# Cross-attention on one core: masks moved to VectorE, low parts of values and of the next stage's weights moved to GpSimd

**Profiler page.** One profiled execution on the slowest core, in us unless ns is written; L12 is line 12 of the kernel. 1 busy time (PEld: TensorE's weight loads), 2 busy tenths in 40 slices (PEclk: granted clock), 3 DMA queues, 4 the chain that ended last, 5 costly groups with the idle time before them and its releaser, 6 DMA issues. The chain is left out here.

```text
span 749.6 us, 11830 instructions
## 1 busy us (share of the span) xinstructions
PE 667.1 (89%) x3742; PEld 546.1 (73%) x3742; DVE 514.1 (69%) x805; ACT 406.3 (54%) x686; POOL 424.9 (57%) x275
## 2 busy tenths in 40 slices
PE   5779999999958978889898599999979899989997
PEld 4569989989947866767676467777757687567776
DVE  4846766766755766767666629999976925678765
ACT  3356766676556538767767555444424434344452
POOL 3368869859742416655557336667637866433431
PEclk9989999999987997999999989999989999899999
DMA  5686557657632400000000021111101135366732
GB/s 171 195 289 214 229 214 240 243 203 237 215 111 78 176 21 1 2 1 2 0 0 1 10 73 42 42 56 42 42 29 42 43 113 193 122 208 192 228 108 70
DMA packets 33463, 84.28 MB, mean 112 GB/s; under 512 B 5136, under 2 KB 12880, under 8 KB 33424
## 3 DMA queue, kind: packets, MB, share of 16 engines
q1 hardware_dynamic: 33424, 83.78, 33.5%
HBM read 82.45 MB, written 1.31 MB: 112 GB/s over the span
## 5 line engine op out<-in xcount | busy, mean ns | idle before, releaser
L781 POOL TENSOR_TENSOR xa_probs<-xa_probs,xa_mask 128x512 f32<-128x512 f32 x64 | 90.6, 1436 | 56.3 <-ACT xa_probs L530 50.1
L1484 POOL TENSOR_TENSOR ff_G<-ff_G,ff_gate 128x1024 f32 (+1 forms) x32 | 81.9, 2558 | 67.5 <-ACT ff_gate L1616 67.5
L1181 POOL TENSOR_TENSOR sa_p_lo<-sa_probs,sa_p_hi 128x512 fp32r<-128x512 f32 x64 | 82.2, 1287 | 49.9 <-ACT sa_p_hi L1211 49.0
L640 DVE TENSOR_TENSOR xa_pT_lo<-xa_psP,xa_pT_hi 128x512 fp32r<-128x512 f32 x64 | 41.2, 685 | 51.7 <-ACT xa_pT_hi L538 51.7
L2052 POOL TENSOR_TENSOR ff_d_lo<-ff_d_raw,ff_d_hi 128x256 fp32r<-128x256 f32 x32 | 33.3, 1042 | 64.3 <-ACT ff_d_hi L2033 64.3
L786 POOL TENSOR_TENSOR xa_vals_lo<-xa_vals_raw,xa_vals_hi 128x1024 fp32r<-128x1024 f32 x24 | 61.0, 2543 | 10.7 <-ACT xa_vals_hi L520 10.7
L1611 ACT ACTIVATE ff_G<-ff_psU,ff_bup 128x1024 f32 (+1 forms) x32 | 35.8, 1118 | 55.8 <-PE ff_psU L1690 55.7
L1616 ACT ACTIVATE ff_gate<-ff_psG,ff_bgate 128x1024 f32<-128x1024 f32 x32 | 35.8, 1118 | 51.0 <-PE ff_psG L1690 50.9
L538 ACT ACTIVATE xa_pT_hi<-xa_psP 128x512 fp32r<-128x512 f32 x64 | 34.7, 596 | 51.3 <-PE xa_psP L837 51.3
L1997 DVE TENSOR_TENSOR ff_h_lo<-ff_G,ff_h_hi 128x1024 fp32r<-128x1024 f32 x32 | 42.2, 1320 | 27.5 <-ACT ff_h_hi L2036 26.6
L1649 POOL TENSOR_TENSOR ff_w_lo<-ff_w_raw,ff_w_hi 128x512 fp32r<-128x512 f32 x32 | 51.5, 1610 | 12.6 <-ACT ff_w_hi L1607 12.6
(11 more groups left out here) (289 smaller groups left out, 1839.1 us busy)
## 6 DMA issues: line engine op xcount, KB each, us to landing
xa_keysT_raw<-in_ctxT SPq DMA_DIRECT2D x32, 512.0 KB, 3.5
xa_mask<-in_mask SPq DMA_DIRECT2D x32, 512.0 KB, 4.3
xa_vals_raw<-in_ctx_ SPq DMA_DIRECT2D x32, 512.0 KB, 3.6
ff_scores<-fs_scratch SPq DMA_DIRECT2D x64, 256.0 KB, 3.3
ff_w_raw<-in_up_gate SPq DMA_DIRECT2D x32, 256.0 KB, 2.6
ff_d_raw<-in_down SPq DMA_DIRECT2D x32, 128.0 KB, 2.9
X<-in_x SPq DMA_DIRECT2D x4, 256.0 KB, 4.0
out<-X SPq DMA_DIRECT2D x8, 128.0 KB, 1.8
```

The costliest lines, as they stand in the source:

```text
L781: nc.gpsimd.tensor_tensor(probs[:, j % 2, q, :], probs[:, j % 2, q, :], mask[:, j % 2, q, :], ALU.mult).then_inc(masked, 1)
L1181: nc.gpsimd.tensor_tensor(p_lo[:, r], probs[:, r], p_hi[:, r].bitcast(F32), ALU.subtract).then_inc(plo_done, 1)
L1484: return nc.gpsimd.tensor_tensor(row(c), row(c), gate[:, s], ALU.mult)
```

**Starting point.**

| | before |
|---|---|
| median of 3 runs | 748.53 us (745.6 to 753.15) |
| the profiled execution: its time, its span | 751.69 us, 749.6 us |
| busy over the span: TensorE, VectorE, ScalarE, GpSimd | 667.1, 514.1, 406.3, 424.9 us |
| from 112 to 131 us (19.00 us), in turn 2: TensorE, VectorE, ScalarE, GpSimd | 19.00, 12.20, 12.53, 19.00 us |
| from 206 to 225 us (19.00 us), where the last turn begins: the same | 11.20, 11.00, 10.56, 9.35 us |
| mean granted clock in these two stretches | 1.00, 0.86 |
| mask product on GpSimd (L781) | 64 times, 1436 ns each |
| low values on GpSimd (L786) | 24 times, 2543 ns each |

**Task.**

```python
def xattn(q1, key, value, weights, bias, drop_mask):      # 4 batches, 256 queries, 4096 keys, D = 256
    scores = jnp.einsum('bqd,bkd->bqk', q1, key) / 0.72
    attn = jax.nn.softmax(scores, axis=-1) * drop_mask
    o = jnp.einsum('bqk,bkd->bqd', attn, value) + bias
    return jnp.einsum('bqd,de->bqe', o, weights)

x = x + xattn(layernorm(x), ctx, ctx, xattn_weights, xattn_bias, mask)   # mask: (4, 256, 4096)
x = x + self_attention(layernorm(x), Wq, Wk, Wv, Wout, bout)
x = x + routed_ffn(layernorm(x), ...)
```

**Change tried.** In every turn VectorE multiplies the masks, and GpSimd only takes low values, now in the last turn too. In the scoring turns VectorE masks block 0 after the low parts of the finished outputs and ahead of its first score copies, block 1 after the update, and block j+1 in block j, between the low parts of the next keys and the score copies. In the last turn it masks block 0 first, block 1 after the normalization, and block j+2 in block j. The low part of self-attention's projection weights (128x1536) moves from VectorE's turn 1, block 5, to GpSimd's.

```diff
--- before.py
+++ after.py
@@ -640,13 +640,12 @@
                     nc.vector.tensor_tensor(pT_lo[:, j % 2, :, cols], psP[j % 2][q][:].rearrange("p (c q) -> p c q", c=KC),
                                             pT_hi[:, j % 2, :, cols].bitcast(F32), ALU.subtract).then_inc(plo_done, 1)
 
-            def split_values(b, j):
-
-                dve.wait_ge(vhi_done, blocks(b, j))
-
-                dve.wait_ge(vlo_done, blocks(b, j - 1))
-                nc.vector.tensor_tensor(vals_lo[:, j % 2], vals_raw[:, j % 2], vals_hi[:, j % 2].bitcast(F32),
-                                        ALU.subtract).then_inc(vlo_done, 1)
+            def apply_mask(b, j):
+                dve.wait_ge(mask_in[j % 2], slot_loads(b, j))
+                for q in range(NQ):
+                    dve.wait_ge(exp_done, tiles(b, j, q))
+                    nc.vector.tensor_tensor(probs[:, j % 2, q, :], probs[:, j % 2, q, :], mask[:, j % 2, q, :],
+                                            ALU.mult).then_inc(masked, 1)
 
             def save_scores(b, j):
 
@@ -696,8 +695,9 @@
                     split_queries(0)
                     split_keys(0, 1)
                 if not scoring:
-                    split_values(i - 1, 0)
+                    apply_mask(i - 1, 0)
                     prep.layernorm(dve, 0)
+                    apply_mask(i - 1, 1)
                 for j in range(NJ):
                     if finishing and j == 0:
                         split_outputs(i - 2)
@@ -706,6 +706,10 @@
                     if scoring:
                         if 0 < j < NJ - 1:
                             split_keys(i, j + 1)
+                        if weighing and j == 0:
+                            apply_mask(i - 1, 0)
+                        if weighing and 0 < j < NJ - 1:
+                            apply_mask(i - 1, j + 1)
                         save_scores(i, j)
                     elif j > 0:
                         prepare(j, 0)
@@ -713,11 +717,13 @@
                         split_probs(i - 1, 0)
                         if finishing:
                             update(i - 2)
+                        if scoring:
+                            apply_mask(i - 1, 1)
                     if not scoring:
                         if j == 0:
                             prepare(j, 0)
-                        if j + 1 < NJ:
-                            split_values(i - 1, j + 1)
+                        if j + 2 < NJ:
+                            apply_mask(i - 1, j + 2)
                         prepare(j, 1)
                     if first and 1 <= j < B:
 
@@ -730,10 +736,6 @@
                     if isinstance(i, int) and i == 1 and j == 3:
                         dve.wait_ge(whi_done, 1)
                         nc.vector.tensor_tensor(w_lo[:], w_raw[:], w_hi[:].bitcast(F32), ALU.subtract).then_inc(wlo_done, 1)
-                    if isinstance(i, int) and i == 1 and j == 5:
-                        dve.wait_ge(wqkvhi_done, 1)
-                        nc.vector.tensor_tensor(prep.w_lo[:], wqkv_raw[:], prep.w_hi[:].bitcast(F32), ALU.subtract
-                                                ).then_inc(prep.wlo_done, 1)
                     if weighing and j == NJ - 2:
                         row_sums(i - 1)
                     if more and j == NJ - 2:
@@ -774,13 +776,6 @@
 
         @block.gpsimd
         def _(pool):
-            def apply_mask(b, j):
-                pool.wait_ge(mask_in[j % 2], slot_loads(b, j))
-                for q in range(NQ):
-                    pool.wait_ge(exp_done, tiles(b, j, q))
-                    nc.gpsimd.tensor_tensor(probs[:, j % 2, q, :], probs[:, j % 2, q, :], mask[:, j % 2, q, :],
-                                            ALU.mult).then_inc(masked, 1)
-
             def split_values(b, j):
                 pool.wait_ge(vhi_done, blocks(b, j))
                 nc.gpsimd.tensor_tensor(vals_lo[:, j % 2], vals_raw[:, j % 2],
@@ -803,11 +798,13 @@
             def turn(i, scoring, weighing, finishing, more):
                 if weighing:
                     for j in range(NJ):
-                        apply_mask(i - 1, j)
-                        if scoring:
-                            split_values(i - 1, j)
+                        split_values(i - 1, j)
                         if j == 1:
                             add_bias(i - 1)
+                        if j == 5 and isinstance(i, int) and i == 1:
+                            pool.wait_ge(wqkvhi_done, 1)
+                            nc.gpsimd.tensor_tensor(prep.w_lo[:], wqkv_raw[:], prep.w_hi[:].bitcast(F32), ALU.subtract
+                                                    ).then_inc(prep.wlo_done, 1)
                         if j == 2 and isinstance(i, int) and i == 1:
                             pool.wait_ge(prep.pick_in, 16)
                             source = prep.pick[:].rearrange("p (g a) -> p g a", a=1).to_broadcast([P, prep.PAIRS, P])
```

**Outcome.** New time over old: 1.0327, so slower.

| | before | changed |
|---|---|---|
| median | 748.12 us (10 runs) | 770.17 us (10 runs, 765.59 to 774.43) |
| ratio, 95% interval | | 1.0327 (1.0285 to 1.037) |
| span of the profiled execution | 749.6 us | 773.8 us |
| busy: TensorE, VectorE, ScalarE, GpSimd | 667.1, 514.1, 406.3, 424.9 us | 677.9, 590.4, 408.1, 360.0 us |

The ratio is over fast executions alone, and the kernel before also had slow ones, the profiled one (751.69 us) among them, so it is not the quotient of the two medians. The change costs about 22 us. The page of the changed kernel first: the groups of the masks, now on VectorE, and of GpSimd's low values (busy us, mean ns of one | idle before).

A forecast was written before the change was run, and what follows sets the result against it. The prediction took TensorE to set the pace of steady blocks, so only turn starts and the last turn change: +2.6 - 0.7 - 2 - 1 = about -1 us, from 748.5 to 747.4 us, range 742 to 752.

The forecast's parts named there:

- TensorE sets the pace, so taking masks off GpSimd gives nothing in steady blocks: Steady cross-attention blocks: transposes wait only 0.7 us in all for masks from 65 to 185 us, so no time is removed.
- A block's pair of masks costs VectorE 1.4 us, so it works 5.7 of the 6.54 us that a block takes: Steady blocks: two masks of about 0.7 us raise VectorE's work from 4.3 to 5.7 us, still within 6.54.
- The other side: Strongest way to end slower: VectorE passes 6.54 us, 24 blocks lose 0.4 us each, 757 us; slower by over 1% 0.09.
- The starts of turns 2 and 3 cost 1.3 us each, since VectorE masks behind the output low parts: Block 0 of turns 2 and 3: the weighing waits some 1.3 us longer, 2.6 us for the two turns.
- Turn 1 gives 0.7 us back: Start of turn 1: no output parts stand in front of the masks, and quicker masks save 0.7 us.
- In the last turn the projection comes 2 us sooner: Last turn: output low parts start about 217.6 instead of 219.52, so projection, update and all behind come 2 us sooner.
- The 1 us more that was hoped for there: Later in the last turn: VectorE no longer waits for ScalarE's high values, worth 0 to 2 us, counted as 1.

**Why the prediction was wrong: a mask beside GpSimd's subtraction.**

The prediction was 747.4 us (742 to 752), with 79% on a change within 1%. Measured were 770.17 us against 748.12, ratio 1.0327 (1.0285 to 1.037).

**The main cause.** The change moved the mask products, two per block, from GpSimd to VectorE, and left GpSimd the subtractions that make the low parts of the values. In the changed kernel VectorE's first mask product of a block, which reads two SBUF tensors, starts about 0.15 us after GpSimd's subtraction of 2.5 us, and waits for its end (the lockout). A pair of masks takes 3.49 us where it takes 1.28 without GpSimd. That fills VectorE, so that VectorE and not TensorE sets the steady block: 6.97 us in place of 6.54, about 5 us over the 12 steady blocks. The larger part, nearly 16 us, comes at the turn starts and beside the weights' low part (3.87 us on GpSimd), where TensorE waited up to 3.17 us at a time for a mask. With GpSimd's subtractions cut to 16 of 1024 columns, and VectorE's program untouched, the kernel took 745.01 us (ratio 0.9984, 0.9956 to 1.0012): 25.2 us less, which is all of the loss. With all the work kept and the subtraction merely held back until the masks were done, it took 754.05 us, and the three scoring turns (the part of the kernel that scores one batch while it weighs another) 173.3 us in place of 193.9 (171.4 before the change). With the subtraction done twice it took 811.24 us, in one run. That it is a wait for the end and not a shared bandwidth shows in where the masks end: begun 0.16, 0.95 and 1.31 us into a subtraction (at 73.18, 112.78 and 119.73 us), each ended 0.55 us behind that subtraction's end, where a mask alone takes 0.68.

This is what the Trainium skill, SBUF — State Buffer, section "SBUF: two separate sides", says of the port pair that VectorE and GpSimd share: "an exclusive lock, not a bandwidth split", held for the whole instruction by whichever starts first of a VectorE operation with two SBUF inputs and a GpSimd operation that reads SBUF. The traces agree: the pair ended 1.15 us after GpSimd's instruction, VectorE's score copies and probability low parts, which read PSUM, kept 0.67 to 0.69 us in every kernel, and with two subtractions in a row the first mask ran between them.

**"TensorE sets the pace, so taking masks off GpSimd gives nothing in steady blocks."** Right, for the kernel before. TensorE was busy 19.00 of 19.00 us from 112 to 131 us, and the steady block took 6.55 us again both with the short subtraction and with the one held back.

**"A block's pair of masks costs VectorE 1.4 us, so it works 5.7 of the 6.54 us that a block takes."** This is the step that failed. By itself the price is right: 1.28 us for a pair. But it was worked out from a subtraction of 1024 columns that took 1.43 us in the kernel before, on the silent assumption that this mean held the worst of the contention. It did not. The same subtraction takes 1.22 us where GpSimd leaves it alone. Between 65 and 185 us it began 18 times, never behind GpSimd's subtraction of 2.5 us, but with GpSimd idle, or behind a GpSimd instruction of 1.3 us. The longest took 2.06 us, and the mean delay was 0.2. GpSimd paid too, as its masks of 1.29 us took 1.55 in the mean there. Two lines of the kernel before show both sides:

```profile
119.55 3.55 POOL L781 TENSOR_TENSOR xa_probs<-xa_probs,xa_mask 128x512 f32<-128x512 f32 x2
119.95 1.99 DVE L633 TENSOR_TENSOR split_lo<-xa_keysT_raw,split_hi 128x1024 fp32r<-128x1024 f32 x1 [0.15 <-ACT split_hi L514]
```

Of the two masks, the first took 1.30 us while VectorE's subtraction waited, the second 2.28 while it waited for VectorE. The prediction had these masks at up to 1.76 us beside a subtraction; six in this stretch took 2.27 to 2.29 and one 2.83. That the delay of VectorE was small was a matter of phase. The change put two instructions behind each other that ScalarE releases together: VectorE's masks follow the low part of the keys, GpSimd's low values follow the high part of the values, and the collision then came in every block at its full length. The price to use for a pair was 1.3 us of work and 2.2 of waiting; with the 3.5 us of other work that VectorE has in such a block of the changed kernel (69.7 to 73.2 us) that is 7.0 us, over 6.54.

**The other side, as it was named.** The prediction named this mechanism, two engines slowing each other until VectorE passes 6.54 us, and priced it at 0.4 us for each of 24 blocks, 757 us. The 0.4 us were right for a steady block (6.97 against 6.54), but only 12 of the 24 were steady, 5.1 us in all. The others lost more: 6.0 us in the two blocks beside the weights' low part, 2.9 us at the first block of turns 2 and 3 each, where a pair of masks took 2.6 us and the next pair 3.3 and 3.9. The last turn took 70.2 us against 66.9 before. How much of that is the lockout stays open: with the short subtraction it took 65.7 us, but with the same last turn as the changed kernel 71.8 us where the subtraction was held back in the turns before and 65.5 where it was done twice, at mean granted clocks of 0.88, 0.83 and 0.96 (0.87 in the changed kernel). And it had a chance of 0.09 together with all else that is slower by over 1%, too little for something that the rows before already showed at work on both engines.

**"The starts of turns 2 and 3 cost 1.3 us each, since VectorE masks behind the output low parts."** Right in kind, near in size. With the short subtraction, which removes nearly all of the lockout, the weighing of turn 2 began 9.19 us after the bias of the exponentials (109.63 against 100.44), before the change 8.24 us (107.67 against 99.43): 0.95 us, and in turn 3 0.88. In the changed kernel it began 11.30 and 10.44 us after.

**"Turn 1 gives 0.7 us back."** Not seen. With the short subtraction turn 1 took 59.8 us and with the subtraction held back 58.6, before 58.5.

**"In the last turn the projection comes 2 us sooner."** Right without the lockout: with the short subtraction it began 6.06 us after the bias, before 8.01. In the changed kernel it began 7.17 us after, as the normalization ahead of it took 2.88 us beside GpSimd's subtraction (0.75 alone). The 1 us more that was hoped for there did not come: the turn took 70.2 us against 66.9. Even with the short subtraction it gained 1.2 us in all, and not 3.

**What to carry to other kernels.**

Before an elementwise operation with two SBUF operands goes from GpSimd to VectorE, or the other way, ask what the other engine does at that moment: the mean of a similar instruction in the old trace holds the contention of the old phase only. Price such a move at its own time plus up to the other engine's whole instruction, and see whether the engine still fits its block. Where it doesn't, set the GpSimd instruction beside VectorE work that reads PSUM: one added wait gave back 16 of 22 us here, though the kernel was still not faster than before the change (754.05 us). And a group that shows no idle time, with a mean well above that of like work, may be waiting inside its spans: lay its timeline beside that of the other engines.
